# A drain as the signal: TensorE's group signals in the attention and linear loops of a graph network

## The chip, the cores and the metric

The kernel runs on one core of a Trainium2 chip. The metric is the device time of one execution in microseconds (us), as the median of several runs. A second, separate execution was recorded by the hardware profiler; all rows below are of that one.

## The reference: four graph layers with residuals

There are 3125 nodes of 128 features and 53125 edges sorted by target node (25000 drawn edges in both directions and one self loop per node). Each of four layers takes `h = max(layernorm(x), 0)` and adds its result to `x`:

- Layer 0, graph attention with one head: a score per edge from its two nodes, a softmax over the edges of each target, and the weighted sum of source rows.
- Layer 1, a relational layer: the row of a source under its edge's relation (one of 8) is summed over the edges of each target; then a root weight, a bias and a ReLU.
- Layer 2, two graph convolutions: source rows scaled by inverse root degrees and summed by target, each followed by a normalization over the whole graph and a ReLU.
- Layer 3, two transformer convolutions with four heads: query times key per edge, an edge weight in both key and value, a softmax by target, and the weighted sum of values; then a skip weight.

So there are six passes over all edges: one attention, three plain ("linear") sums, two more attentions.

## The kernel before, in words

Edges are cut into 13 chunks of 32 tiles of 128 edges. Four tiles are a group, so each pass has 104 groups. As edges are sorted by target, the targets of a group lie in a span of at most 512 nodes; the four tiles' offsets in that span are data and are loaded into registers for each group.

A *linear* step (`linear`, line 1562) is one group: GpSimd gathers four tiles of source rows with four indirect DMAs (`linear_gathers`, a ring of 8 groups; its wait for a free slot is on `rows_used`). TensorE multiplies each tile by a one-hot matrix of targets and so sums the edges into 512 columns of PSUM, `NU`, of which there are two; between the first and the second tile a matmul with zero weights clears the rest of the bank (`clear_rest`). The last matmul adds one to `rows_used`. VectorE then adds the bank to the sums of all nodes in SBUF at the span's place (line 1223) and adds one to `lin_used`, which frees the bank. In the second and third linear pass every seventh group is not gathered but picked from an on-chip copy of the table by matmuls (`pick`, line 1549), one tile at a time, behind other groups.

An *attention* step (`attention`, line 1465) does three groups' work at different ages. `expand(s + 1)` spreads the targets' query rows over the edges by four tiles of matmuls into `QX` and signals `expand_done`: VectorE's products, ScalarE's copy of edge terms and the DMA queue that loads query windows wait for it. `node_sums(s - 12)` first loads four offsets (`offsets`, line 1456), waits for the one-hots (`s_ready`) and VectorE's messages (`msg_ready`), sums the messages into `NU` and signals `nu_ready`, then waits until VectorE has used the other bank `MTB` (`ex_used`), sums the softmax's factors into it and signals `ex_ready`. VectorE's `add_sums` (line 985) waits for both signals in turn; ScalarE's `edge_onehots` waits for `ex_ready` before it writes a buffer again. In the first three steps of every eight, the *hops* of a chunk's softmax follow: transposes and small matmuls that alternate with VectorE's scans. GpSimd gathers ahead of all this into a ring of 24 groups (first attention) or 15 (the other two), and waits for `msg_ready` when it is full. When the last gather is done, the last 13 groups still have to be summed.

[...]

The lines that change are these four, each the last statement of a group:

```
last.then_inc(S["expand_done"], 1)      # line 1485
last.then_inc(S["nu_ready"], 1)         # line 1522
last.then_inc(S["ex_ready"], 1)         # line 1529
last.then_inc(S["rows_used"], 1)        # line 1580
```

Here `last` is the group's last matmul.

Of the kernel before, what the change touches and what calls it, by code (L numbers as in the profile page):

```python
# [31 lines left out]
def gnn_stack_kernel(nc, A, out):  # L32
# [50 lines left out]
    with ctx:  # L83
# [5 lines left out]
        def sem(name):  # L89
            return ctx.enter_context(nc.semaphore(name))  # L90
# [179 lines left out]
        S = {n: sem(n) for n in names}  # L270
# [43 lines left out]
        def by_matmul(p, k):  # L314
            return p > 0 and k % TURN == TURN - 1
# [11 lines left out]
        def linear_rows(p, k):  # L327
            if by_matmul(p, k):
                return picked
            q = FETCH_NO[p, k] % LRING  # L330
            return lrows[:, TPG * q:TPG * q + TPG, :]
# [5 lines left out]
        def in_slot(s, ring_size):  # L337
            return s // ring_size + 1
# [11 lines left out]
        def onehot_of(k, s):  # L350
            if s % TS < 2:
                return ST[:, s % TS, :]
            more = prod[:] if k == 0 else Wr[:].rearrange("p (a r) d -> p a (r d)", a=2)
            return more[:, s % TS - 2, :]
# [1009 lines left out]
        def _(pe):  # L1364
            I = ident

            def mm(o, l, r, start=True, stop=True):
                return pe.matmul(o, l, r, start=start, stop=stop)  # L1368
# [3 lines left out]
            for x, to in ((src_in, MID[:]), (type_in, MTB[:]), (ew_in, QXf[0])):  # L1372
                for c in range(NCH):
                    last = pe.transpose(to[:, TPC * c:TPC * (c + 1)], x[:, c, :], I[0:TPC, 0:TPC])
# [8 lines left out]
            for q in range(2):  # L1383
                last = pe.transpose(QXf[1][:, 512 + D * q:512 + D * (q + 1)], Rq[q][:, 2 * D:3 * D], I[:])
# [3 lines left out]
            for q in range(2):  # L1388
                mm(QXf[0][:, 512 + 4 * q:516 + 4 * q], wqT[:, q, :], WeH8[q][:, 4:8])
                last = mm(QXf[0][:, 520 + 4 * q:524 + 4 * q], hrow[:, q, :], WeH8[q][:, 4:8])  # L1390
# [65 lines left out]
            def offsets(s, name):  # L1456

                return [0] + load_values(pe, tile_offI[0:1, TPG * s:TPG * s + TPG], f"{name}_{s}", TPG, SPAN - P)[1:]

            def clear_rest(bank, rows):  # L1460

                mm(bank[0:rows, P:SPAN], zeros_w[:, 0:rows],
                   fpen[:, 1:TPG, :].rearrange("q c p -> q (c p)"), False, False)

            def attention(a):
                k, b, cb = a["k"], att_base(a), a["k"] * NCH
                L3 = k > 0
                ex = 8 if L3 else 3
                kb = (k - 1) * NG
                sb0 = SBASE[k]  # L1470

                def expand(s):

                    c, g = divmod(s, GPC)
                    pe.wait_ge(S["st_ready"], b + s + 1)
                    pe.wait_ge(qwin_in[s % QS], 16 * TPG * (k * (NG // QS) + in_slot(s, QS)))
                    if L3:
                        if s >= 2:
                            pe.wait_ge(S["qwe_kept"], kb + s - 1)
                    elif g == 0 and c >= 2:  # L1480
                        pe.wait_ge(S["am_ready"], cb + c - 1)
                    for t in range(TPG):
                        to = QX[s % 2][:, t, 0:132] if L3 else QXf[c % 2][:, 4 * (TPG * g + t):4 * (TPG * g + t) + 4]
                        last = mm(to, onehot_of(k, s)[:, t * P:(t + 1) * P], qwin[:, s % QS, t, 0:a["ww"]])
                    last.then_inc(S["expand_done"], 1)

                def turn_scores(c):
                    pe.wait_ge(S["alpha_ready"], cb + c + 1)
                    x = (alpha if L3 else alphax)[:].rearrange("p h t -> p (h t)")
                    pe.transpose(MID[:, 0:P], x, I[:]).then_inc(S["xT_ready"], 1)  # L1490

                def tile_ends(c):
                    pe.wait_ge(S["scans_ready"], cb + c + 1)
                    mm(MID[0:1, P:2 * P], Fs[:, P - 1:P], I[:])
                    mm(MID[0:1, 2 * P:3 * P], Bs[:, 0:1], I[:]).then_inc(S["rows_ready"], 1)

                def tile_starts(c):
                    pe.wait_ge(S["rowscan_ready"], cb + c + 1)
                    mm(MID[:, 384:385], before_row[:], ones_row[:, 0:1])
                    mm(MID[:, 385:386], after_row[:], ones_row[:, 0:1]).then_inc(S["cols_ready"], 1)  # L1500

                def turn_maxima(c):
                    pe.wait_ge(S["M_ready"], cb + c + 1)
                    pe.transpose(MID[:, 0:P], Ms[:], I[:]).then_inc(S["MT_ready"], 1)

                def spread_changes(c):
                    pe.wait_ge(S["delta_ready"], cb + c + 1)
                    mm(MID[:, 386:387], delta_feat[:], ones_row[:, 0:1])
                    mm(MID[0:ex, 387:388], (delta_ext3 if L3 else delta_ext0)[:, 0:ex], ones_row[:, 0:1]
                       ).then_inc(S["fac_psum"], 1)  # L1510

                def node_sums(s):

                    c, g = divmod(s, GPC)
                    off = offsets(s, f"off_{k}")
                    pe.wait_ge(S["s_ready"], sb0 + s + 1)
                    pe.wait_ge(S["msg_ready"], b + s + 1)
                    for t in range(TPG):
                        last = mm(NU[s % 2][:, ds(off[t], P)], msg[:, s % 2, t, :], Sb[:, s % SBN, t, :], t == 0, t == TPG - 1)
                        if t == 0:  # L1520
                            clear_rest(NU[s % 2], P)
                    last.then_inc(S["nu_ready"], 1)
                    if s:
                        pe.wait_ge(S["ex_used"], b + s)
                    for t in range(TPG):
                        last = mm(MTB[0:ex, ds(off[t], P)], pe8[:, c % 2, 0:ex, TPG * g + t], Sb[:, s % SBN, t, :], t == 0, t == TPG - 1)
                        if t == 0:
                            clear_rest(MTB, 8)
                    last.then_inc(S["ex_ready"], 1)

                HOPS = {0: (turn_scores, tile_ends), 1: (tile_starts, turn_maxima), 2: (spread_changes,)}
                for s in range(-1, last_step):
                    if 0 <= s + 1 < NG:
                        expand(s + 1)
                    if 0 <= s - LAG < NG:
                        node_sums(s - LAG)
                    c, r = divmod(s - GPC, GPC)
                    if r in HOPS and 0 <= c < NCH:
                        for hop in HOPS[r]:
                            hop(c)  # L1540

            def turn_sources():

                pe.wait_ge(S["src_turned"], 1)
                for j in range(3):
                    pe.transpose(MID[:, j * P:(j + 1) * P], src_f[:, j * P:(j + 1) * P], I[:])
                pe.transpose(MID[0:T - 3 * P, 3 * P:4 * P], src_f[:, 3 * P:T], I[:]).then_inc(S["src_turned"], 1)
# [14 lines left out]
            def linear(p):  # L1562

                for k in range(NG):
                    K = NG * p["k"] + k
                    off = offsets(k, f"lin_off_{p['k']}")
                    if K >= 2:
                        pe.wait_ge(S["lin_used"], K - 1)
                    pe.wait_ge(S["s_ready"], SBASE[3 + p["k"]] + k + 1)
                    if by_matmul(p["k"], k):  # L1570
                        pe.wait_ge(S["picked_rows"], TPG * (PICK_NO[p["k"], k] + 1))
                    else:
                        q = FETCH_NO[p["k"], k]
                        pe.wait_ge(lgathered[q % LRING], 16 * TPG * (q // LRING + 1))
                    for t in range(TPG):
                        last = mm(NU[k % 2][:, ds(off[t], P)], linear_rows(p["k"], k)[:, t, :], Sl[:, k % GPC, t, :],
                                  t == 0, t == TPG - 1)
                        if t == 0:
                            clear_rest(NU[k % 2], P)
                    last.then_inc(S["rows_used"], 1)  # L1580
                    if p["k"] == 0 and k == 0:
                        turn_sources()
                    if (p["k"], k) in PICK_AT:
                        pick(*PICK_AT[p["k"], k])
# [28 lines left out]
            for x, to in ((dst_rel, NU[0][:]), (dst3[0][0:TPC], NU[1][:])):  # L1613
                for c in range(NCH):
                    last = pe.transpose(to[:, TPC * c:TPC * (c + 1)], x[:, c, :], I[0:TPC, 0:TPC])
# [10 lines left out]
            norm_tables(1, 2, 2)  # L1626
            self_loops(0)
            linear(LIN[1])
            graph_sums(0)
            for b in range(NBK):  # L1630
# [41 lines left out]
```

## Time and profile before

| | |
|---|---|
| timed runs, median (lowest to highest of 3) | 3619.7 us (3617.65 to 3622.22) |
| span of the profiled execution | 4373.3 us |
| TensorE busy, matmuls / weight loads | 2772.5 us (63%) / 2066.4 us (47%) |
| VectorE busy | 2080.3 us (48%) |
| ScalarE busy | 1555.8 us (36%) |
| GpSimd busy | 2378.9 us (54%) |
| chain that ended last | TensorE 39%, "another core or an unknown queue" 23%, VectorE 16%, issue 14% |

The span runs from the first to the last instruction of the profiled execution, which is a run of its own; the timed runs are not profiled. Busy times are of the engine, not of its sequencer: a drain, a register load or a wait is not counted in them. The ends of matmuls in the profile are modelled. In the chain, "another core or an unknown queue" stands where a wait ended and the profile shows no instruction that ended with it.

### The profile page before, as it was taken

How to read it: one execution, taken by the hardware profiler on the slowest of the kernel's cores; microseconds unless marked ns; L12 is line 12 of the kernel's file. 1: busy time of each engine (PE TensorE's matmuls, PEld its weight loads, DVE VectorE, ACT ScalarE, POOL GpSimd, SP SyncE). 2: the span in 40 equal slices, each digit the busy share in tenths (PEclk: the TensorE clock that was granted, in tenths of full speed). 3: DMA queues.
4: the chain of work that ended last, by engine and by line, in shares of the span. 5: the costliest groups of instructions: out<-in, count | busy, mean ns of one | idle time of the engine just before them, and what ended most of it. 6: DMA issues, size and time to landing. Idle time of an engine off the chain costs nothing.

```text
span 4373.3 us, 52346 instructions
## 1 busy us (share of the span) xinstructions
PE 2772.5 (63%) x15364; PEld 2066.4 (47%) x15364; DVE 2080.3 (48%) x4427; ACT 1555.8 (36%) x3919; POOL 2378.9 (54%) x2449
## 2 busy tenths in 40 slices
PE   3168777882333356787767777547677673666667
PEld 2056555642232343555535555335555553555555
DVE  5034334542222245565545666335556562555557
ACT  2044444540000033333343333234445422454443
POOL 1745555116666636666466665345666634666663
PEclk9986667885555567898878899567778785888777
DMA  4322222131111112222122221344555525455551
GB/s 87 69 56 60 59 58 61 27 126 49 46 47 48 45 54 53 52 54 53 39 74 53 53 54 39 94 129 136 143 145 142 142 65 138 134 147 144 140 140 42
DMA packets 351657, 360.74 MB, mean 82 GB/s; under 512 B 125199, under 2 KB 274390, under 8 KB 351382
## 3 DMA queue, kind: packets, MB, share of 16 engines
q0 software_dynamic: 89600, 211.77, 18.5%
q1 hardware_dynamic: 255638, 143.69, 12.7%
q10 hardware_dynamic: 6148, 1.93, 0.3%
q8 instruction: 139, 2.28, 0.2%
q14 instruction: 132, 1.07, 0.1%
HBM read 327.08 MB, written 30.26 MB: 82 GB/s over the span
## 4 chain that ended last, share of the span: by engine, by line
PE 39%; another core or an unknown queue 23%; DVE 16%; issue 14%; ACT 3%; SPq 2%; DMA 1%; DVEq 1%; ACTq 0%; POOL 0%; POOLq 0%
PE QX L1368 19%; PE NU L1368 12%; PE MTB L1368 6%; DVE sums_transposed L834 4%; DVE extra_sums_transposed L834 2%; DVE gathered_rows L834 2%; SPq L436 1%; DVE query_key_products L834 1%; DVE messages L834 1%; PE MID L1368 1%; DVE scan_scores L981 1%; DVE messages L1008 1%; ACT window_distance L698 1%; ACTq L601 0%
## 5 line engine op out<-in xcount | busy, mean ns | idle before, releaser
L532 POOL DMA_INDIRECT gathered_rows<-key_value_rows,src_index x832 | 841.2, 1011 | 614.6 <-DVE messages L834 330.7
L834 DVE TENSOR_TENSOR sums_transposed<-sums_transposed,NU 128x512 f32 x624 | 425.6, 682 | 1164.4 <-remote 804.9
L549 POOL DMA_INDIRECT gathered_rows<-gcn_rows,src_index x720 | 682.9, 949 | 472.7 <-issue 195.4
L1368 PE MATMUL NU<-gathered_rows 128*128 128x128 f32 x2496 | 451.8, 318 | 492.9 <-DVE sums_transposed L834 369.3
L1368 PEld LDWEIGHTS NU<-gathered_rows 128*128 128x128 f32 x2496 | 416.7, 226 | 533.6 <-DVE sums_transposed L834 397.5
L532 POOL DMA_INDIRECT gathered_rows<-gat_rows,src_index x416 | 397.6, 956 | 391.8 <-DVE messages L1008 192.7
L1368 PE MATMUL MTB<-edge_node_onehot,edge_factors 128*8 128x128 f32 (+1 forms) x2496 | 461.2, 317 | 220.8 <-DVE extra_sums_transposed L834 189.6
L549 POOL DMA_INDIRECT gathered_rows<-relation_rows,src_relation_index x416 | 397.1, 955 | 209.9 <-issue 120.1
L1368 PE MATMUL NU<-edge_node_onehot,messages 128*128 128x128 f32 x2496 | 491.7, 328 | 28.2 <-issue 27.9
L794 ACT ACTIVATE gathered_rows<-iota_window,dst_in_window_by_edge 128x128 f32<-128x128 f32 x832 | 265.1, 389 | 613.0 <-remote 422.3
L1368 PEld LDWEIGHTS NU<-edge_node_onehot,messages 128*128 128x128 f32 x2496 | 444.7, 238 | 49.2 <-issue 38.3
L729 ACT ACTIVATE edge_node_onehot<-iota_window,dst_in_window_by_edge 128x128 f32<-128x128 f32 x1248 | 394.8, 387 | 140.1 <-remote 111.7
L1368 PEld LDWEIGHTS MTB<-edge_node_onehot,edge_factors 128*8 128x8 f32 (+1 forms) x2496 | 225.8, 101 | 374.4 <-DVE extra_sums_transposed L834 208.5
L1368 PE MATMUL QX<-query_window,gathered_rows 128*128 128x384 bf16 x1120 | 251.5, 373 | 142.4 <-DVE gathered_rows L834 81.8
L1368 PE MATMUL QX<-query_window,node_edge_onehot 128*128 128x132 f32 (+1 forms) x1248 | 209.0, 309 | 194.7 <-issue 133.8
L834 DVE TENSOR_TENSOR extra_sums_transposed<-extra_sums_transposed,MTB 8x512 f32 (+1 forms) x312 | 209.8, 673 | 232.4 <-remote 157.4
L698 ACT ACTIVATE window_distance<-dst_in_window_row,minus_partition 128x512 bf16<-128x512 bf16 x312 | 224.1, 718 | 254.3 <-issue 91.5
L1368 PEld LDWEIGHTS QX<-query_window,node_edge_onehot 128*128 128x128 f32 x1248 | 184.8, 226 | 226.4 <-issue 222.0
L709 ACT COPY query_edge_term<-QX 128x16 f32<-128x16 f32 x208 | 37.9, 182 | 707.7 <-DVE query_key_products L834 614.5
L1368 PE MATMUL QX<-query_window,relation_weights 128*128 128x132 f32 x832 | 185.7, 393 | 124.7 <-issue 68.8
L1368 PE MATMUL NU<-start_penalty,zero_weights 128*128 128x384 bf16 x624 | 241.3, 387 | 3.7 <-issue 3.7
L649 ACT ACTIVATE inverse_deviation<-window_distance,epsilon 128x5 f32<-128x5 f32 (+2 forms) x24 | 7.1, 298 | 649.9 <-DVE window_distance L880 649.9
(294 smaller groups left out, 4378.0 us busy)
## 6 DMA issues: line engine op xcount, KB each, us to landing
query_window<-query_rows SPq DMA_DIRECT2D x832, 66.0 KB
dst_in_window_row<-dst_in_window SPq DMA_DIRECT2D x156, 256.0 KB
gathered_rows<-key_value_rows,src_index POOLq DMA_INDIRECT x832
relation_rows<-gathered_rows SPq DMA_DIRECT2D x25, 512.0 KB
gathered_rows<-gcn_rows,src_index POOLq DMA_INDIRECT x720
dst_in_window_row<-src_place_and_block SPq DMA_DIRECT2D x28, 256.0 KB
gathered_rows<-gat_rows,src_index POOLq DMA_INDIRECT x416
query_window<-gat_target_scores SPq DMA_DIRECT2D x416, 2.0 KB
```

Of the source, the lines that this page charges most:

```text
L436: sp.dma_start(qwin[:, s % QS, t, 0:a["ww"]].bitcast(u8), win[ds(bases[t], P * row)].rearrange("(p w) -> p w", w=row)).then_inc(qwin_in[s ...
L532: pool.indirect_dma_start(out=rows_of(a, s)[:, t, :], out_offset=None, in_=a["table"], in_offset=bass.IndirectOffsetOnAxis(ap=srcI[:, TPG ...
L549: pool.indirect_dma_start(out=linear_rows(p["k"], k)[:, t, :], out_offset=None, in_=p["table"], in_offset=bass.IndirectOffsetOnAxis(ap=p[" ...
L649: act.activation(rstd[:, s:e], mv[:, s:e, 1], ACT.Sqrt, bias=eps_t[:]).then_inc(S["sqrt_done"], 1)
L698: own.step(act.activation(STa[:, s % 2, :], drow_sb[:, half, q:q + TPG * P], ACT.Square, bias=neg_iota_p[:]))
L709: act.copy(qwe[:, s // GPC % 2, :, TPG * g:TPG * (g + 1)].rearrange("p h t -> p t h"), QX[s % 2][:, :, D:D + HEADS]).then_inc(S["qwe_kept" ...
L729: last = act.activation(to[:, t, :], iota_j[:], ACT.Square, bias=dstP[:, TPG * s + t:TPG * s + t + 1], scale=-1.0)
L794: last = act.activation(to[:, t, :], iota_j[:], ACT.Square, bias=dstP[:, TPG * k + t:TPG * k + t + 1], scale=-1.0)
L834: return dve.tensor_tensor(o, x, y, op)
L981: d.step(dve.tensor_reduce(alphax[:, :, TPG * g:TPG * g + TPG].rearrange("p h t -> p t h"), prod[:, s % 2, :].rearrange("p (t h d) -> p t ...
L1008: last = dve.tensor_scalar(msg[:, s % 2, t, :], v[:, t - t0, 0, :], pe8[:, s // GPC % 2, 0, at + t:at + t + 1], None, ALU.mult)
L1368: return pe.matmul(o, l, r, start=start, stop=stop)
```

## The change

In the loops of the three attentions and the three linear passes, the signal is taken from the group's last matmul and put on a drain of TensorE's queue right behind it. Nothing else is changed: the values that others wait for, the order and the matmuls are as before. Signals outside these loops, and those of the hops and the picks, stay on their matmuls.

```diff
@@ expand (attention)
-                    last.then_inc(S["expand_done"], 1)
+                    pe.drain().then_inc(S["expand_done"], 1)
@@ node_sums (attention)
-                    last.then_inc(S["nu_ready"], 1)
+                    pe.drain().then_inc(S["nu_ready"], 1)
...
-                    last.then_inc(S["ex_ready"], 1)
+                    pe.drain().then_inc(S["ex_ready"], 1)
@@ linear
-                    last.then_inc(S["rows_used"], 1)
+                    pe.drain().then_inc(S["rows_used"], 1)
```

## Rows read from the trace of the kernel before

**Rows 1.** The page's first line: span and instructions.

```profile
span 4373.3 us, 52346 instructions
```

**Rows 2.** Gather loops: stretch, us, PE PEld DVE ACT POOL busy (count), clock, DMA, GB/s.

```profile
93.00:799.00 706.00, 447.52 (x2362) 349.10 (x2363) 241.57 (x776) 277.80 (x631) 397.62 (x416) 0.77 0.30 60
970.00:1556.00 586.00, 193.69 (x904) 170.38 (x903) 151.05 (x221) 3.74 (x10) 397.32 (x417) 0.57 0.18 47
1624.00:2147.00 523.00, 392.21 (x2249) 257.55 (x2248) 308.12 (x317) 203.78 (x530) 341.00 (x360) 0.87 0.22 56
2192.00:2714.00 522.00, 391.44 (x2261) 259.20 (x2260) 304.37 (x292) 203.50 (x530) 341.35 (x360) 0.87 0.22 56
2799.00:3498.00 699.00, 449.50 (x2644) 358.12 (x2643) 355.99 (x821) 313.69 (x801) 420.63 (x416) 0.74 0.51 141
3588.00:4287.00 699.00, 441.39 (x2641) 351.91 (x2641) 356.26 (x820) 312.41 (x800) 420.13 (x416) 0.77 0.52 141
```

**Rows 3.** GpSimd's gathers: line, engine, operation, count, busy us, mean ns, idle before.

```profile
L532 POOL DMA_INDIRECT gathered_rows<-key_value_rows,src_index x832 | 841.2, 1011 | 614.6 <-DVE messages L834 330.7
...
L549 POOL DMA_INDIRECT gathered_rows<-gcn_rows,src_index x720 | 682.9, 949 | 472.7 <-issue 195.4
...
L532 POOL DMA_INDIRECT gathered_rows<-gat_rows,src_index x416 | 397.6, 956 | 391.8 <-DVE messages L1008 192.7
L549 POOL DMA_INDIRECT gathered_rows<-relation_rows,src_relation_index x416 | 397.1, 955 | 209.9 <-issue 120.1
```

**Rows 4.** Timeline of the first linear loop: start us, length us, what, idle before.

```profile
1103.63 1.49 PE L1368 MATMUL NU<-gathered_rows 128*128 128x128 f32 x6
...
1105.84 0.95 POOL L549 DMA_INDIRECT gathered_rows<-relation_rows,src_relation_index  x1 [0.30 <-issue]
1107.09 0.94 POOL L549 DMA_INDIRECT gathered_rows<-relation_rows,src_relation_index  x1 [0.30 <-issue]
...
1117.38 0.69 DVE L834 TENSOR_TENSOR sums_transposed<-sums_transposed,NU 128x512 f32 x1 [14.11 <-remote]
1117.52 0.95 POOL L549 DMA_INDIRECT gathered_rows<-relation_rows,src_relation_index  x1 [4.48 <-remote]
```

**Rows 5.** Waits, whole span: who waited for whom, us in total, times, longest.

```profile
DVE sums_transposed L834 <- remote: 804.9, 128, 22.5
```

**Rows 6.** VectorE's waits in the loop of attention 1 (2799 to 3498 us).

```profile
DVE sums_transposed L834 <- remote: 120.1, 20, 8.9
```

**Rows 7.** VectorE's waits behind that loop (3506 to 3588 us), the leading entry.

```profile
DVE extra_sums_transposed L834 <- PE MTB L1368: 5.2, 10, 1.2
```

**Rows 8.** TensorE's drain at the program's end: count, ns min/median/max, first and last start.

```profile
L83 PEldq DRAIN  x1: 895/895/895, 4368.3 to 4368.3; - x1
```

**Rows 9.** Timeline, TensorE's last two passes.

```profile
4368.52 0.58 PE L1368 MATMUL QX<-skip_weight,h_transposed 128*128 128x128 f32 x2
```

**Rows 10.** The sequencer's load of a group's offsets, whole span: ns min/median/max.

```profile
L358 PEldq TENSOR_LOAD <-tile_offsets_in_span x624: 326/331/517, 246.2 to 4330.3; - x156
```

**Rows 11.** The sequencer's wait for messages, line 1517: ns min/median/max.

```profile
L1517 PEldq EVENT_SEMAPHORE  x312: 51/51/51, 246.8 to 4330.7; - x156
```

**Rows 12.** Timeline, TensorE in a step of attention 1.

```profile
3228.08 1.17 PE L1368 MATMUL QX<-query_window,node_edge_onehot 128*128 128x132 f32 x8
3229.09 0.38 PE L1368 MATMUL NU<-edge_node_onehot,messages 128*128 128x128 f32 x2
...
3229.47 0.83 PE L1368 MATMUL NU<-edge_node_onehot,messages 128*128 128x128 f32 x6
```

**Rows 13.** Timeline, TensorE at the end of attention 1: hop steps, then plain steps.

```profile
3509.29 0.49 PE L1368 MATMUL NU<-edge_node_onehot,messages 128*128 128x128 f32 x2
...
3522.73 0.49 PE L1368 MATMUL NU<-edge_node_onehot,messages 128*128 128x128 f32 x2
...
3523.98 0.39 PE L1368 MATMUL MTB<-edge_node_onehot,edge_factors 128*8 128x128 f32 x2
...
3525.11 0.49 PE L1368 MATMUL NU<-edge_node_onehot,messages 128*128 128x128 f32 x2
```

## The prediction

> **What bounds the kernel now.** I read the page's span first, because it does not fit the timed runs: the profiled execution spans 4373.3 us [rows 1], the median of the three timed runs is 3619.7 us. The sum below needs to know which of the two holds the work that the change touches.
>
> Next the busy time by stretch [rows 2]. The six rows are the six loops in which GpSimd gathers edge rows (attention, three linear loops, two attentions). They last 706, 586, 523, 522, 699 and 699 us, 3735 in all, so 638 us lie outside them. No engine is busy for more than three quarters of any of the six; GpSimd has 341 to 421 us in each.
>
> Then what GpSimd does in them. It issues 832 + 720 + 416 + 416 = 2384 gathers [rows 3], and while nothing holds it, one starts every 1.25 us: 1105.84, 1107.09 and so on [rows 4]. A step of four gathers takes 5.0 us at that pace, and 2384 gathers take 2980 us. The profiled loops are 755 us longer than that.
>
> What they are longer by is seen in the same rows. TensorE ends a group at 1105.12 and has long ended the one before; VectorE, which has only TensorE's signal to wait for, adds that earlier one at 1117.38, after 14.11 us of idling, and GpSimd, out of free slots, starts its next gather at 1117.52 [rows 4]. All through the trace, VectorE's additions waited 804.9 us in 128 waits of this kind [rows 5]. The row says "remote", since no instruction ends where the signal comes. In the loop of attention 1 that wait still leads the list with 120.1 us [rows 6]; in the 82 us behind that loop, where TensorE works as densely but no gather is issued, the leading entry is 5.2 us in ten waits [rows 7]. So in this profiled execution TensorE's own signals come late while gathers run.
>
> Do they come late in the timed runs too? GpSimd's pace and what lies outside the loops make 2980 + 638 = 3618 us, against a median of 3619.7. That is nearly all of it, which leaves no room for 755 us of late signals. I take it that the timed runs are paced by GpSimd at 5.0 us a step, with signals on time, and that the 754 us between span and median are the late signals. The sum is made on the span with these taken out, 3618, which I set equal to the median.
>
> **The change, part by part.** Behind each group's last matmul stands a drain, and the drain gives the signal: three a step in 3 x 104 attention steps (expand_done, nu_ready, ex_ready), one in each of 3 x 104 linear steps (rows_used), 1248 in all. No matmul is added or removed, no transfer moves, and no DMA queue is passed.
>
> *The signal itself.* One drain of TensorE is in the trace, at the end of the program. It starts at 4368.3 and takes 895 ns [rows 8], with four matmuls still to be done; the last begins at 4368.52 and ends at 4369.10 [rows 9]. So a drain waits for the matmuls and ends some 0.1 us behind the last. The signal gains nothing when matmul signals are on time and loses up to 0.1 us. [...]
>
> *What is queued behind it.* The sequencer that issues TensorE's work stands still in the drain, and all that it used to do under running matmuls comes after:
> - Behind expand: loading four window offsets (331 ns [rows 10]), the wait for messages (51 ns [rows 11]), then the first weight load. The next group's first matmul now follows expand's start by 1.01 us (3228.08 to 3229.09 [rows 12]), so it comes right behind the eighth. With the drain the last matmul first runs out (its length is 0.28 us, from six in 0.83 us at 0.11 apart [rows 12]) and the drain ends (0.1), then load and wait (0.38): 0.76, less the 0.11 that the next start takes anyway, is 0.65 us. For the register steps that turn offsets into addresses I allow 0.1, an estimate with no row behind it: 0.75 us.
> - Behind the node sums: 0.28 + 0.1, where the start of the next group now comes 0.2 us behind the last one's (the two groups have different widths; 3522.73 to 3523.98 is 1.25 us for eight passes at 0.11 and one of 0.16 [rows 13]). About 0.2 us.
> - Behind the extra sums: 0.2 us the same way, and a standing wait: 0.25. In the steps without expand, the offset load follows here, and it is 0.65.
>
> So one attention step costs TensorE about 1.2 us more, a linear step 0.2 (a pick follows) to 0.75. Bounds: from below, the sequencer's work hides in waits that exist anyway and a step loses nothing; from above the drain costs its whole row, 0.9 us, three times: 2.7 us a step.
>
> *Beside what.* A step of TensorE at its higher clock is 1.01 (expand) + 1.25 + 1.13 (3523.98 to 3525.11) = 3.4 us [rows 12, 13]. Softmax hops come on top: the three hop steps from 3509.29 to 3522.73 take 13.44 us instead of 3 x 2.38 [rows 13], so 6.3 us per eight steps, 0.8 a step. Before: 4.2 of GpSimd's 5.0 us, hidden. After: 5.4. TensorE becomes the bound, by 0.4 us a step. Of 312 attention steps some 273 have gathers beside them: 273 x 0.4 = 109 us. I take three quarters, 80 us, because the ring of 15 slots and the hops' waits swallow part.
>
> *The tail.* Behind the last gather 13 groups are left in each attention, and the last nine run at 2.38 us a step, TensorE's matmuls back to back (3522.73, 3525.11 [rows 13]). Nothing covers them: 3 x 9 x (0.2 + 0.65) = 23 us. The hop steps ahead of them add about 3 x 4 x 0.4 = 5 us.
>
> *Linear loops.* TensorE needs 194 us of 586 in the first, 392 of 523 in the others [rows 2]; 104 x 0.75 = 78 us at most fit into each. Nothing, as long as GpSimd paces at 520 and 450 us; if that cover is gone, up to 2 x 50 us.
>
> Sum: 80 + 23 + 5 = 108 us; 3620 + 108 = about 3730.
>
> **Rivals.**
> *A, faster: the timed runs hold late signals too, and a signal given by the sequencer is not held up.* For it: the lateness is in the trace, at TensorE alone, and 2384 gathers at 1.25 us is a pace read under the profiler. GpSimd's own busy time is only 841 + 683 + 398 + 397 = 2319 us [rows 3], so 2319 + 638 = 2957 is the least, and up to 663 us could be waits. Against it: 3618 matches without any. If half of 663 goes and the 108 come: about 3400.
>
> *B, no change: GpSimd covers all.* The hops' waits take up the drains and the tail finds its offsets loaded early. For it: TensorE idles for 250 us in each attention loop [rows 2]. Against it: the tail's matmuls touch. About 3622.
>
> [...]
>
> **How the numbers follow.** Forecast 0.58, alone 3640 to 3880: the tails and nothing else at the low end; at the high end 0.9 us a step more, for 273 steps (246 us). A 0.20, B 0.10, C 0.12. Slower by over 0.2% (7 us, about what a measurement of this kernel tells from no change) is 0.58 + 0.12 = 0.70; within it 0.10; faster 0.20. The range runs from 3580 to 3900: it takes in B and the edges of A and C, and leaves out most of A (0.12) and of C (0.08).
>
> **What would show it.** In the changed profile: the gap between expand's last and the sums' first matmul at 0.75 to 0.9 us instead of 0.11; tail steps of some 3.2 us instead of 2.38; drains that end about 0.1 us behind the last matmul. If the late waits go and the timed runs fall with them, A is right. If late waits go from the profile and the time does not fall, the lateness was the profiled execution's own. [...] The prediction is wrong if tail steps stay at 2.4 us, or if GpSimd's gathers still start every 1.25 us through whole attention loops.

## The result, and the profile after

The changed kernel takes 3777.6 us (median of four runs, 3764.3 to 3795.8) against 3619.7 (3617.7 to 3622.2): a ratio of 1.0447, interval 1.0421 to 1.0473, so 157.9 us slower. The profiled execution after is one of these runs, 3785.06 us. The first two lines of its page:

```profile
span 3783.1 us, 53594 instructions
...
PE 2720.8 (72%) x15364; PEld 2019.8 (53%) x15364; DVE 2094.4 (55%) x4427; ACT 1567.0 (41%) x3919; POOL 2393.1 (63%) x2449
```

The profile before [rows 1] can't be set against that, with its 4373.3 us, so the kernel before was profiled once more, unchanged (first experiment below). The first line of that page, and VectorE's leading wait (waiter, releaser: us in total, times, longest):

```profile
span 3615.1 us, 52346 instructions
```

```profile
DVE sums_transposed L834 <- PE NU L1368: 734.1, 285, 5.4
```

The 804.9 us of waits for late signals [rows 5] are not there: no wait in this trace has "remote" as its releaser. All that follows is read against this second profile. First the six loops, from the first to the last group of sums (stretch, us, busy time and count of PE, PEld, DVE, ACT, POOL, granted clock, DMA share, GB/s). Before, unchanged:

```profile
177.00:664.00 487.00, 445.81 (x2747) 343.88 (x2748) 276.98 (x890) 308.40 (x729) 341.67 (x353) 0.80 0.36 75
758.00:1279.00 521.00, 245.31 (x934) 211.30 (x935) 155.51 (x226) 0.26 (x1) 395.40 (x412) 0.50 0.20 53
1346.00:1791.00 445.00, 366.09 (x2332) 259.57 (x2333) 307.15 (x303) 196.58 (x515) 333.90 (x353) 0.93 0.24 61
1832.00:2277.00 445.00, 365.83 (x2330) 259.74 (x2331) 306.10 (x295) 195.92 (x514) 334.57 (x352) 0.93 0.24 60
2426.00:2941.00 515.00, 403.87 (x2750) 327.35 (x2750) 365.01 (x833) 313.88 (x817) 367.67 (x358) 0.88 0.58 162
3056.00:3574.00 518.00, 401.70 (x2747) 325.47 (x2747) 364.00 (x833) 313.14 (x815) 372.27 (x360) 0.88 0.58 161
```

And after:

```profile
178.00:823.00 645.00, 535.05 (x2745) 397.15 (x2746) 277.01 (x890) 311.49 (x724) 338.23 (x351) 0.69 0.27 56
917.00:1439.00 522.00, 245.60 (x935) 211.29 (x935) 155.46 (x226) 0.38 (x1) 396.49 (x412) 0.50 0.20 52
1505.00:1950.00 445.00, 367.78 (x2330) 258.06 (x2331) 307.07 (x305) 198.98 (x515) 334.43 (x353) 0.96 0.24 61
1992.00:2437.00 445.00, 371.16 (x2331) 261.99 (x2331) 304.99 (x295) 197.42 (x513) 334.43 (x352) 0.95 0.24 60
2583.00:3103.00 520.00, 400.76 (x2746) 307.15 (x2747) 369.88 (x832) 314.43 (x815) 367.42 (x357) 0.96 0.58 160
3220.00:3741.00 521.00, 396.35 (x2742) 304.57 (x2740) 369.28 (x832) 313.97 (x813) 369.68 (x359) 0.97 0.58 160
```

This is the whole result in two tables. Attention 0 went from 487 to 645 us, +158. The linear loops moved by 1 us at most, attentions 1 and 2 by 5 and 3. And the granted clock fell in one loop alone, from 0.80 to 0.69; in attentions 1 and 2, with the same drains, it rose from 0.88 to 0.96 and 0.97.

The drains themselves, after (engine, operation, count, ns min/median/max, first and last start; PEldq is the queue that issues TensorE's work), and what waits for them:

```profile
L1485 PEldq DRAIN  x312: 873/1139/2962, 139.2 to 3694.6; - x156
...
L1522 PEldq DRAIN  x312: 770/947/2033, 178.2 to 3741.5; - x156
...
L1529 PEldq DRAIN  x312: 660/845/1828, 180.7 to 3742.8; - x156
...
L1580 PEldq DRAIN  x312: 760/2023/2678, 916.9 to 2436.4; - x156
```

```profile
DVE sums_transposed L834 <- PEq L1580: 612.3, 198, 5.4
DVE sums_transposed L834 <- PEq L1522: 271.6, 186, 6.5
DVE extra_sums_transposed L834 <- PEq L1529: 178.8, 208, 1.9
```

The longest of these waits in total, 612.3 us, belongs to the linear loops, and it costs nothing there: VectorE waited in the same place before the change (734.1 us over the trace), and the three loops last 522, 445 and 445 us against 521, 445 and 445. GpSimd sets their pace.

What GpSimd does tells which engine binds. Its gathers on line 532, before (count, ns min/median/max, first and last start; then for what it idled), unchanged kernel:

```profile
L532 POOL DMA_INDIRECT gathered_rows<-key_value_rows,src_index x832: 942/946/1867, 2352.7 to 3536.7; - x167
L532 POOL DMA_INDIRECT gathered_rows<-gat_rows,src_index x416: 940/944/2947, 94.3 to 625.0; - x139
...
  DVE messages L1008: 2.4, 8
```

and after:

```profile
L532 POOL DMA_INDIRECT gathered_rows<-key_value_rows,src_index x832: 942/946/1756, 2509.1 to 3697.8; - x167
L532 POOL DMA_INDIRECT gathered_rows<-gat_rows,src_index x416: 938/944/2171, 93.8 to 702.7; - x139
...
  DVE messages L1008: 94.0, 43
```

The 832 gathers of attentions 1 and 2 take 1184.0 us before and 1188.7 after: GpSimd still sets their pace. The 416 of attention 0 took 530.7 us, 1.28 each, and take 608.9 now: GpSimd idles 94.0 us for VectorE's messages, that is for free slots. The ring is full, and TensorE is the bound there. Much of the loss shows only behind the last gather: from its start to the end of the loop it is 39 us before (625.0 to 664) and 120 us after (702.7 to 823), 81 of the 158 us.

### The profile page after: what moved, and what is told of

Read it like the earlier page. It is cut to its first block, busy times and chain, and to the rows that moved or that the text cites. A ratio compares the mean times of both kernels' runs of the same rounds, so it can differ in the third digit from the quotient of the medians.

```text
span 3783.1 us, 53594 instructions
## 1 busy us (share of the span) xinstructions
PE 2720.8 (72%) x15364; PEld 2019.8 (53%) x15364; DVE 2094.4 (55%) x4427; ACT 1567.0 (41%) x3919; POOL 2393.1 (63%) x2449
## 4 chain that ended last, share of the span: by engine, by line
issue 21%; PEld 19%; POOL 18%; PE 15%; PEldq 9%; DVE 8%; DMA 5%; ACT 3%; SPq 1%; ACTq 1%; DVEq 0%; POOLq 0%
POOL gathered_rows L549 11%; PEld QX L1368 9%; PEld NU L1368 8%; POOL gathered_rows L532 7%; PE QX L1368 7%; PE NU L1368 4%; PE MTB L1368 3%; PEldq L1580 3%; PEld MTB L1368 2%; PEldq L358 2%; DMA query_window<-query_rows 2%; PEldq L1529 1%; DVE gathered_rows L834 1%; SPq L436 1%; PEldq L1522 1%
## 5 line engine op out<-in xcount | busy, mean ns | idle before, releaser
L834 DVE TENSOR_TENSOR sums_transposed<-sums_transposed,NU 128x512 f32 x624 | 427.4, 685 | 884.2 <-PEq L1580 612.3
L1368 PE MATMUL NU<-gathered_rows 128*128 128x128 f32 x2496 | 511.3, 340 | 369.4 <-DMA gathered_rows<-relation_rows,src_relation_index 273.3
L1368 PEld LDWEIGHTS NU<-gathered_rows 128*128 128x128 f32 x2496 | 459.6, 244 | 431.2 <-issue 358.3
L1368 PE MATMUL NU<-edge_node_onehot,messages 128*128 128x128 f32 x2496 | 471.3, 319 | 191.6 <-issue 129.7
L532 POOL DMA_INDIRECT gathered_rows<-gat_rows,src_index x416 | 402.6, 968 | 291.9 <-issue 113.4
L1368 PEld LDWEIGHTS NU<-edge_node_onehot,messages 128*128 128x128 f32 x2496 | 407.2, 222 | 244.3 <-issue 196.1
L1368 PE MATMUL MTB<-edge_node_onehot,edge_factors 128*8 128x128 f32 (+1 forms) x2496 | 438.4, 306 | 25.8 <-DVE extra_sums_transposed L834 0.8
L1368 PE MATMUL QX<-query_window,gathered_rows 128*128 128x384 bf16 x1120 | 208.1, 334 | 64.7 <-DVE gathered_rows L834 44.7
L834 DVE TENSOR_TENSOR query_key_products<-QX,gathered_rows 128x512 f32<-128x512 f32 x208 | 141.0, 678 | 110.2 <-DMA gathered_rows<-key_value_rows,src_index 53.6
L733 ACT ACTIVATE edge_node_onehot<-edge_node_onehot 128x512 f32<-128x512 f32 x312 | 196.5, 630 | 9.9
```

Source lines behind the costliest of these rows:

```text
L532: pool.indirect_dma_start(out=rows_of(a, s)[:, t, :], out_offset=None, in_=a["table"], in_offset=bass.IndirectOffsetOnAxis(ap=srcI[:, TPG ...
L733: act.activation(to, to, ACT.Relu, bias=1.0, scale=-1.0).then_inc(S["s_ready"], 1)
L834: return dve.tensor_tensor(o, x, y, op)
```

## The experiments

Each difference is taken against the median of the kernel before in the same comparison (3618.1, 3622.7 and 3615.7 us in the three).

**The kernel before once more**, unchanged.

> The kernel before, unchanged, for a second profile of it. If the late group signals were an accident of one profiled execution, this profile spans about 3618 us, as the timed executions do, and the wait of VectorE on the first bank is near nothing. If they belong to every profiled execution of this program, it spans about 4370 us again, with some 800 us of VectorE's time put down to those waits.

3617.1 us, span 3615.1. The late signals belonged to the one profiled execution of [rows 1]; what made them late stays open.

**Drains in attention 0 alone**, at all three signals:

```
-last.then_inc(S["expand_done"], 1)      # likewise nu_ready, ex_ready
+(pe.drain() if k == 0 else last).then_inc(S["expand_done"], 1)
```

> Drains in attention 0 alone, everything else as before. Theory 1 (each drain stalls TensorE's queue by a fixed time at an unchanged clock, so the three attentions share the 158 us about equally, some 45 to 55 each): 3665 to 3675 us. Theory 2 (most of the loss sits in attention 0, where TensorE has the granted clock 0.71 in the kernel after, against 0.90 and 0.92 in the other two): 3710 to 3725 us, that is +90 to +105.

3755.9 us (3741.3 to 3779.6), +137.8, ratio 1.0388 (1.0340 to 1.0436). This is theory 2, and more than its range of +90 to +105 us.

**Drains in attentions 1 and 2 alone** (`k > 0` in the same three places):

> Drains in attentions 1 and 2 alone. Theory 1: two thirds of the loss, +100 to +110, so 3720 to 3730 us. Theory 2: +50 to +65, so 3670 to 3685 us, nearly all of it in the tails behind the gather loops (22 steps each at 3.19 us in place of 2.39) and in the hop steps.

3630.4 us (3622.6 to 3638.3), +12.3, ratio 1.0037 (1.0024 to 1.0049). Below both theories: two attentions together cost less than a tenth of what the first costs alone.

**Drains in the linear loops alone:**

> Drains in the linear loops alone. Both theories: the loops keep GpSimd's pace of 1.25 us for one gather, so 3615 to 3630 us, no change that can be measured. A rival: the drains' wait there comes on top, 0.2 us for each of 312 signals, +60 us.

3617.5 us, ratio 0.9995 (0.9985 to 1.0004): no change. The three parts add up to 137.8 + 12.3 - 0.7 = 149.4 of the 157.9 us; the rest is within the interval of the whole, 9 us either way.

**One drain at a time, attention 0 alone**: behind expand, behind the node sums, behind the extra sums.

> Of the three drains, only the one behind the expand matmuls, in attention 0 alone. From the profile with all three there, a plain step's pieces grew by 0.73 us behind expand (0.91 to 1.64), 0.14 behind the node sums (1.23 to 1.37) and 0.33 behind the extra sums (1.13 to 1.46). Theory A (attention 0 is bound by TensorE all through, so the pieces add up over 103 steps): +75 us, 3690 to 3700. Theory B (before, GpSimd's pace of 5.0 us for four gathers is the bound from the middle of the loop on, and hides part): +35 to +55 us, 3655 to 3675.

> Only the drain behind the node sums, in attention 0 alone. Theory A: 0.14 us in 103 steps, +14 us, 3630 to 3635. Theory B: nothing, 3615 to 3622.

> Only the drain behind the extra sums, in attention 0 alone. Theory A: 0.33 us in 103 steps, +34 us, 3650 to 3656; the three singles then sum to +123 of the +138 us of all three. Theory B: +5 to +15 us, and the three singles sum to well under half of the +138, since the first share of each is hidden.

Node sums: 3620.5 us, ratio 0.9995 (0.9984 to 1.0006), nothing. Extra sums: 3632.6 us, +9.9, ratio 1.0036 (1.0020 to 1.0051). Both are theory B: GpSimd's pace hides a small stall. Expand alone has a median of 3699.2 us, but its four runs lie at 3640.8, 3665.9, 3732.5 and 3773.6 us, which gives no verdict on its size, nor on what the three singles sum to; the median falls into theory A's range, but no run does. The runs are ordered by the granted clock of the whole run: 0.814, 0.811, 0.790, 0.787. One and the same kernel scatters over 133 us, which neither theory had in it. The run that was profiled, 3665.9 us, lies where theory B has it; its loop of attention 0:

```profile
179.00:708.00 529.00, 449.55 (x2741) 344.36 (x2740) 278.19 (x889) 307.99 (x724) 338.33 (x351) 0.81 0.33 69
```

The granted clock is that of the unchanged kernel (0.80), and the loop is 42 us longer all the same. What takes the other runs to 3732.5 and 3773.6 us no trace shows; that the single drain behind expand lies where attention 0 tips over is a guess.

The stalls are read where TensorE ran at the higher of two clock levels (the pass that clears a bank, 128x384 in bf16, takes 326 ns there and 527 at the lower). A plain step of attention 0 in the unchanged kernel (timeline of TensorE: start us, length us, line, what, idle before):

```profile
308.57 1.06 PE L1368 MATMUL QX<-query_window,node_edge_onehot 128*128 128x4 f32 x8
309.48 0.47 PE L1368 MATMUL NU<-edge_node_onehot,messages 128*128 128x128 f32 x2
...
310.71 0.38 PE L1368 MATMUL MTB<-edge_node_onehot,edge_factors 128*3 128x128 f32 x2
...
311.84 1.05 PE L1368 MATMUL QX<-query_window,node_edge_onehot 128*128 128x4 f32 x8
```

```profile
404.24 0.46 PE L1368 MATMUL NU<-edge_node_onehot,messages 128*128 128x128 f32 x2 [0.66 <-DVE messages L1008]
...
405.61 0.38 PE L1368 MATMUL MTB<-edge_node_onehot,edge_factors 128*3 128x128 f32 x2
...
407.07 1.03 PE L1368 MATMUL QX<-query_window,node_edge_onehot 128*128 128x4 f32 x8 [0.26 <-issue]
408.71 0.46 PE L1368 MATMUL NU<-edge_node_onehot,messages 128*128 128x128 f32 x2 [0.62 <-DVE messages L1008]
```

Expand to node sums 0.91 and 1.64 us, node sums to extra sums 1.23 and 1.37, extra sums to the next expand 1.13 and 1.46: +0.73, +0.14 and +0.33. The pieces of 1.23, 1.13 and 0.91 make a step of 3.27 us, and 4.47 with drains (most plain steps there take 4.44). The profile puts two of the gaps shown down to VectorE's messages, but those of the second had ended at 408.42, and at 413.15 the same gap of 0.62 us stands with "issue", that is without a releaser. What fills the gap is in the sequencer's own records: behind the expand that begins at 402.56 us, the drain starts at 402.6 and takes 1027 ns, the offset load follows at 403.7 (333 ns), the wait for messages at 404.1 (51 ns), and the first matmul of the node sums at 404.24.

**Drains without a signal, attention 0 alone:**

```
 last.then_inc(S["expand_done"], 1)      # likewise nu_ready, ex_ready
+if k == 0:
+    pe.drain()
```

> Attention 0 alone: the signals stay on the matmuls, and a drain without a signal stands behind each. Theory stall (the cost is what the drain holds back in TensorE's queue): as with the signals on the drains, +125 to +140 us, 3743 to 3758. Theory lateness (the cost is that VectorE and ScalarE get the signal later, and TensorE waits for them in turn): 0 to +20 us, 3618 to 3638.

3757.2 us (3721.3 to 3769.7), +134.5, ratio 1.0344 (1.0283 to 1.0406): the same as with the signals on the drains. What the change costs is the standstill of TensorE's queue (behind expand above, a drain of 1027 ns and then the load); when the signal arrives doesn't matter, as far as an interval of some 22 us either way can tell.

**Offsets loaded ahead of the expand drain**, attention 0 alone:

```
+if k == 0 and 0 <= s - 1 - LAG < NG:
+    early[s - 1 - LAG] = offsets(s - 1 - LAG, f"off_{k}")
 (pe.drain() if k == 0 else last).then_inc(S["expand_done"], 1)
```

> Attention 0 alone has all three drains, but the four offset registers of the step's node sums are loaded ahead of the expand drain instead of behind it, while the expand matmuls still run. Theory 1 (the stall of 0.73 us behind expand holds the load's 0.33 us, which nothing covers once the queue is drained): the stall falls to some 0.4 us, a third of it goes, and with it clock is kept: 3690 to 3725 us against 3756 with the load behind the drain. Theory 2 (the stall is the drain's own and the refilling of the weight loads): 3745 to 3760 us.

3721.6 us (3687.8 to 3761.8), +105.9, ratio 1.0340 (1.0273 to 1.0407), 32 us less in the medians than with the loads behind the drain. The ratios, 1.0340 and 1.0388, are only some 17 us apart, their intervals overlap, and one run lies past theory 2's range, so the times leave open what the earlier load is worth. What it does to the stall is in the trace (timeline of TensorE in this kernel):

```profile
400.05 1.03 PE L1368 MATMUL QX<-query_window,node_edge_onehot 128*128 128x4 f32 x8 [0.23 <-issue]
401.46 0.46 PE L1368 MATMUL NU<-edge_node_onehot,messages 128*128 128x128 f32 x2 [0.38 <-issue]
...
405.58 0.46 PE L1368 MATMUL NU<-edge_node_onehot,messages 128*128 128x128 f32 x2 [0.23 <-issue]
```

The idle time ahead of the node sums is 0.38 us instead of 0.62, and in the next step 0.23; most plain steps at the higher level take 4.05 us instead of 4.44. So the load's 0.33 us were part of the stall behind expand.

**The gap filled**: all three drains in attention 0, and five matmuls into an unused part of a bank behind each expand drain; and **the filling alone**, without any drain.

```
 (pe.drain() if k == 0 else last).then_inc(S["expand_done"], 1)   # second kernel: last
+if k == 0:
+    for t in range(5):
+        mm(QXf[0][:, 512:640], I[:], I[:])
```

> Attention 0 alone has all three drains, and behind each expand drain five matmuls of 128x128 into an unused part of a bank, which run while TensorE's queue loads the offsets (0.62 us of idle time there). Theory 1 (of the 138 us, the larger part is the clock, which the idle gaps take from TensorE in this attention): the granted clock over the loop rises from 0.74 to above 0.9, the steps fall to GpSimd's pace, and the time to 3630 to 3670 us. Theory 2 (the stall itself is the cost, the clock a consequence of no weight): the clock may rise, the time stays within 20 us of 3756, or is above it.

> No drain anywhere; behind the expand matmuls of attention 0 the same five extra matmuls. They are work of 0.63 us a step at the full clock. Theory 1: the clock matters more than the work, as TensorE has slack to GpSimd's pace: 3600 to 3625 us, at a higher granted clock. Theory 2: each piece of work in attention 0 costs its length, 0.63 us in 104 steps: +65 us, 3680 to 3690.

3720.6 us (3712.5 to 3728.3), +104.9, ratio 1.0307 (1.0269 to 1.0346); and 3649.4 us (3642.6 to 3656.6), +33.7, ratio 1.0097 (1.0061 to 1.0132). Neither expectation was met, because I had mis-sized the filling: each such matmul is two passes (x1040 in the trace for 5 x 104), so a plain step of the kernel with filling alone lasts 4.39 us, 1.12 more and not 0.63. That made a better comparison than the one planned. The rows below give the stretch from first to last sums, as in the tables above, of three kernels: drains alone, filling alone, both.

```profile
183.00:797.00 614.00, 503.93 (x2749) 376.68 (x2750) 277.56 (x890) 310.96 (x724) 337.50 (x350) 0.75 0.28 59
```

```profile
198.00:695.00 497.00, 474.25 (x3651) 405.29 (x3651) 279.48 (x890) 304.45 (x718) 320.01 (x335) 0.95 0.32 71
```

```profile
198.00:765.00 567.00, 506.02 (x3650) 417.19 (x3649) 279.75 (x890) 305.75 (x718) 319.11 (x333) 0.95 0.28 62
```

Three drains make a plain step 1.17 us longer by idling, the filling makes it 1.12 us longer by work. The first loses 127 us in the loop and has a granted clock of 0.75, the second loses 10 us and has 0.95. (The kernels with filling also begin the loop 15 to 21 us later, as it stands behind the expands ahead of the loop too.) So it isn't the length of the stall alone that makes attention 0 expensive: at the higher clock, GpSimd's pace hides nearly as much. This is inferred from the pair; no run has the drains at that clock without the filling's work. With both, at 0.95, the loop is 70 us longer than with the filling alone: what the filling doesn't cover of the drains, 0.65 us in a step (5.04 against 4.39), in 103 steps, now with nothing left to hide it.

How the granted clock goes with short gaps between groups of matmuls is not settled by this. In attention 0 it was 0.80 before, 0.75 and 0.69 with a gap of 0.6 us and two shorter ones in each step, 0.81 in the profiled run with the drain behind expand alone, and 0.95 with the longest gap filled. In attentions 1 and 2 the same gaps stand beside a rise from 0.88 to 0.96 and 0.97.

**The waits of the softmax hops filled**, no drain: six matmuls ahead of the wait for the scans, eight ahead of that for the maxima, in attention 0.

```
+if k == 0:
+    for t in range(6):                  # eight in turn_maxima
+        mm(QXf[0][:, 512:640], I[:], I[:])
 pe.wait_ge(S["scans_ready"], cb + c + 1)
```

> No drain anywhere; in attention 0 six extra matmuls ahead of TensorE's wait of 0.82 us for the scans and eight ahead of its wait of 1.04 us for the maxima, once in eight steps each. Theory 1 (the falls of the clock behind these waits are what makes a quarter of the steps of attention 0 last 6.15 us instead of 3.27): the clock over the loop rises from 0.80 towards 1 and the loop ends when GpSimd's gathers do, 15 to 25 us earlier: 3595 to 3607 us. Theory 2 (these waits do not set the clock): 3615 to 3625 us.

3613.8 us, ratio 0.9998 (0.9981 to 1.0016): no gain. The clock over the loop rose all the same, from 0.80 to 0.89, so theory 1 was right that filling these waits raises it and wrong about what that is worth:

```profile
177.00:661.00 484.00, 429.47 (x3088) 353.43 (x3088) 280.15 (x890) 307.49 (x731) 341.62 (x353) 0.89 0.34 76
```

TensorE's speed buys nothing here, where GpSimd's gathers set the end: the loop lasts 484 us against 487. None of the kernels beats the one before.

## Why the prediction came out as it did

The side and the range held (3777.6 within 3580 to 3900, forecast 3730). Of the steps behind the number some held closely, and the largest did not.

- *The pace of the timed runs, 3618 us with signals on time*: held, and the second profile of the kernel before spans 3615.1. That the sum met the median within 2 us is luck: in that profile the six stretches from first to last gather last 3055 us together, not 2980, as a gather comes every 1.28 to 1.33 us in the attentions, and all else takes 560 us, not 638.
- *A drain ends just behind the last matmul, and the signal itself costs little*: held. In the kernel with drains in attention 0 alone, a drain behind expand ends 0.02 us behind the modelled end of its last matmul (forecast 0.1), and drains without a signal cost the same.
- *The cost at each signal*: forecast 0.75, 0.2 and 0.25 us, about 1.2 a step; measured in attention 0 0.73, 0.14 and 0.33, 1.2. Behind expand two parts were off and made up for each other: the drain's end came sooner (0.02 instead of 0.1), the steps between it, the load, the wait and the next matmul took some 0.2 us instead of the 0.1, for which the forecast had no row.
- *The tails*: the length of a step held, their number in attention 0 did not. A step there is forecast at 3.2 us, and the last steps of attention 0 after the change come 3.19 apart, against 2.38 [rows 13]. Nine such steps in each of attentions 1 and 2 make 14.6 us, and drains there cost 12.3 in all. In attention 0, counted in the timelines, 11 groups are left when the last gather starts in the unchanged kernel and 25 after the change, not 13: the ring did not swallow TensorE's lateness but put 81 us of it off behind the last gather. TensorE at the end of attention 0, after:

```profile
813.07 0.46 PE L1368 MATMUL NU<-edge_node_onehot,messages 128*128 128x128 f32 x2 [0.62 <-issue]
...
816.26 0.46 PE L1368 MATMUL NU<-edge_node_onehot,messages 128*128 128x128 f32 x2 [0.62 <-issue]
```

- *The linear loops at nothing*: held, 0.9995.
- *The attention loops at 80 us* is the step that failed, and it failed in both directions. It set one step of TensorE, 4.2 + 1.2 = 5.4 us, against GpSimd's 5.0 in all three loops alike. In attentions 1 and 2, in the kernel with drains there alone, a plain step is 4.56 us (3.4 + 1.2 was right), but the three hop steps of eight last 6.11, 6.18 and 4.86 where the clock stays at the higher level. The passes that clear the bank, one in each step, show it (timeline of that kernel):

```profile
2653.42 0.33 PE L1368 MATMUL NU<-start_penalty,zero_weights 128*128 128x384 bf16 x1
...
2659.53 0.33 PE L1368 MATMUL NU<-start_penalty,zero_weights 128*128 128x384 bf16 x1
...
2665.71 0.33 PE L1368 MATMUL NU<-start_penalty,zero_weights 128*128 128x384 bf16 x1
...
2670.57 0.33 PE L1368 MATMUL NU<-start_penalty,zero_weights 128*128 128x384 bf16 x1
...
2675.13 0.33 PE L1368 MATMUL NU<-start_penalty,zero_weights 128*128 128x384 bf16 x1
```

  With five plain steps that is 39.95 us in eight, 5.0 a step. The hops add 0.4 and not 0.8, which fits waits that partly run beside the stalls. And GpSimd takes 5.3 us a step there, not 5.0: its 416 gathers of attention 1 start from 2352.7 to 2901.5 us in the unchanged kernel, 1.32 us apart. So GpSimd's pace covers TensorE, and the term there is near nothing. The prediction's own mark for being wrong, gathers at an unchanged pace through whole attention loops, is met in these two: 1188.7 us for 832 against 1184.0. How much of the cover went can be seen in VectorE's wait for gathered rows, before and then after:

```profile
L834 DVE TENSOR_TENSOR query_key_products<-QX,gathered_rows 128x512 f32<-128x512 f32 x208 | 142.1, 683 | 223.5 <-DMA gathered_rows<-key_value_rows,src_index 167.1
```

```profile
L834 DVE TENSOR_TENSOR query_key_products<-QX,gathered_rows 128x512 f32<-128x512 f32 x208 | 141.0, 678 | 110.2 <-DMA gathered_rows<-key_value_rows,src_index 53.6
```

- In attention 0 the same term is 138 to 158 us instead of a third of 80, and what the sum had left out is the clock that this loop already had: the forecast is reckoned at the higher level throughout. Rival C is the fall of the clock, in all three attention loops. In the unchanged kernel 30 of the 103 steps of attention 0 already begin at the lower level or between the two (by their pass that clears a bank). That was so before anything was added, and it leaves little room: with the three drains in this loop alone, 46 begin there, with the whole change 57. The mean length of that pass over the loop, unchanged and with drains in attention 0 (count, busy us, mean ns):

```profile
L1368 PE MATMUL NU<-start_penalty,zero_weights 128*128 128x384 bf16 x104 | 39.4, 379 | 0.0
```

```profile
L1368 PE MATMUL NU<-start_penalty,zero_weights 128*128 128x384 bf16 x104 | 43.1, 414 | 0.0
```

  With drains in attention 0 alone, the 127 us of the loop split as follows. Steps that begin at the higher level went from 4.35 to 5.14 us on average, those at the lower from 5.62 to 6.95: at the old mix 73 x 0.79 + 30 x 1.33 = 98 us. Sixteen more steps at the lower level, at 6.95 - 5.14 each, make 29. The split hides the point, though: the stall counts in full only because the mean step, 6.0 us at that clock, is past GpSimd's 5.1. At 0.95 a step longer by nearly as much, in work, cost the loop 10 us.
- *Rival A* fell: there were no late signals in the timed runs to be gained. *Rival B*, that GpSimd and the hops cover all, describes attentions 1 and 2 up to their tails. *Rival C*, the clock, describes attention 0. Its chance of 0.12 was an estimate without a run behind it; what the traces show is that a step of attention 0 that begins at the lower level lasts 1.27 us longer in the unchanged kernel and 1.81 with drains, and that attentions 1 and 2 gained clock. The 0.9 us a step at the upper end of the range is shown by no run either: attention 0 lost 158 us in 103 steps, 1.5 a step, and attentions 1 and 2 lost 5 and 3 us in theirs. That the total, 108 us forecast and 157.9 measured, came near is luck: 80 us spread over three loops stood for some 140 in one, too much in two loops against far too little in the third.

## What to carry to other kernels

In these runs a stall on an engine was worth what the engine's step then had above the pace of whoever binds: three drains a step cost 137.8 us in attention 0 and 12.3 in attentions 1 and 2 together. So work out that margin for each loop by itself, and at the clock which that loop is granted, not with the mean of all. Before counting from a profile, set its span beside the timed runs; if they differ, take the pace from the stretches that explain the timed run. A ring between two engines can put the lateness of the one behind off to the end (here 81 of 158 us), so count what is left when the ring is full. And part of what a drain costs on TensorE is what its queue would have done under running matmuls (here 0.33 of 0.73 us for a register load; moved ahead of the drain, it left a gap of 0.38 us instead of 0.62). So try register loads ahead of it.

## What the runs showed of the hardware that I had not expected

- The drains raised the granted clock in attentions 1 and 2, from 0.88 to 0.96 and 0.97. Before, TensorE did its plain steps there in 3.3 us and then stood in two long waits in eight steps, for VectorE's scores and for query windows (3.71 and 3.22 us below); the steps behind them began at the lower level. With drains the idle time is spread over all steps: in the first of these loops after the change, from 2642 to 2677 us, there is a gap of 0.61 to 0.65 us behind each expand and none above 1.08. Two such waits in the unchanged kernel:

```profile
2486.50 0.47 PE L1490 MATMUL MID<-identity,scores 128*128 128x128 f32 x1 [3.71 <-DVE scores L834]
...
2510.25 1.94 PE L1368 MATMUL QX<-query_window,relation_weights 128*128 128x132 f32 x8 [3.22 <-DMA query_window<-query_rows]
```

  That the long waits are the cause is argued from their place, not tried, and why gaps of the same length lower the clock in attention 0 stays open.
- The time of a kernel need not be one number: with one drain behind expand, four runs lay between 3640.8 and 3773.6 us, in the order of their granted clock; what sets them apart is not shown.
- A profiled execution can hold 755 us of late signals from one engine that the timed runs leave no room for and that the second profile of the same kernel does not have.
